# Two wide banks of tiles 26 to 30 added by GpSimd, W1's halves made earlier, and the sums of x1 of chunks 0 to 4 made later

## The chip, the cores and the metric

The kernel runs on all 8 cores of one Trainium2 chip, every core on 256 of the 2048 rows of the batch, with no exchange between them. The metric is the device time in microseconds of the slowest core.

## The reference

```python
e = jnp.stack([tbl_f[ids[:, f]] for f in range(39)], axis=1)      # 2048 x 39 x 16
x1 = relu(einsum('bhd,bmd,shm->bsd', e, e, W1) + b1)              # 128 maps
x2 = relu(einsum('bhd,bmd,shm->bsd', x1, e, W2) + b2)             # 128 maps
z = concatenate([x1.sum(-1), x2.sum(-1)], -1)                     # 2048 x 256
h = maximum(concatenate([z, dense_ctx], 1) @ W_top1 + b_top1, 0)
h = maximum(h @ W_top2 + b_top2, 0)
y = h @ W_top3
```

All of it is in float32. The 39 tables have 1,000 to 125,000 rows of 16 numbers.

## The kernel before

Every core cuts its 256 rows into 10 chunks: four of 16 rows and six of 32. A chunk's columns are its rows times the 16 positions d, so 256 or 512 columns. It also cuts them into 32 tiles of 8 rows, which have 128 (row, d) pairs each, two or four tiles to a chunk.

For a chunk, GpSimd gathers the rows of the tables, SyncE (SP) writes them out as `fields` and loads them back as shifted copies `fac`. VectorE (chunks 0 to 4) or GpSimd (chunks 5 to 9) multiplies two copies into a `pair`, seven to a chunk, which stand for all products of two fields. TensorE sums them with W1 into the PSUM bank `X1` (`contract`). For chunks 5 to 9 two of the seven are split into a high and a low half, for which the halves `w1h` and `w1l` of W1 are needed. ScalarE then makes x1 from `X1` twice (`relu_x1`): a rounded `x1h`, and the exact value back into `X1`. VectorE makes the low part `x1l` of it (`split_x1`) and sums the exact x1 over d into `z1t` (`sum_x1`).

For a tile, TensorE multiplies x1 with W2, for each of the 39 fields, in ten banks: bank 0 has three fields (384 columns), the others four (512). A bank takes three products, x1h with the high and the low part of W2 and x1l with the high part (L911, L912, L918); the last raises `bank_full`. Every field must then be scaled by the tile's x0 of that field and summed over the fields into the four `lanes` of the tile. Banks 0 to 3 are "chain" banks: VectorE scales and adds one field per instruction (`chain`, L721). Banks 4 to 9 are "wide" banks: ScalarE scales the four fields in place in PSUM (L616), and VectorE adds the bank to the lanes in one instruction (`add_wide`, L733). GpSimd sums the four lanes of a finished tile (`sum_lanes`, L489 and L491), ScalarE applies the ReLU (`relu_x2`), and TensorE sums over d (`sum_x2`).

Six banks of PSUM form a ring: `wait_consumed` lets TensorE write the bank of slot s only when slot s - 6 has been consumed. The slots of a period are written out by hand, "WCWWCWCWCW": in period p the chain banks of tile p alternate with the wide banks of tile p - 1. The last period holds only banks of tile 31. VectorE goes through the slots in `ADD_ORDER`, with the wide ones 1.5 slots late. Everything else has a slot of its own in a table (`plan`, `due`): the products of `contract`, the ReLUs, `split_x1` with `sum_x1` right behind it, `turn_x0`. GpSimd works period by period: the low pairs, the lanes of tile p - 2, gathers and pairs. In periods 29 and 30 TensorE also starts the first layer of the last network on z1 (`layer1_z1`), and the rest of that network follows the loop.

W2 comes in five pieces; ScalarE makes the high parts of them and VectorE the low parts (`w2_high`, `w2_low`), from the float32 copy `w2f`, which is not used any more afterwards. Ahead of the first gathers TensorE is kept warm with `WARM` products that nothing uses. ScalarE makes `w1h` at slot `HIGH_W1_AT` (period 4) and VectorE `w1l` at `LOW_W1_AT` (period 5). The first `contract` of a chunk waits for `z1_set` and `low_set` of the chunk before, as the bank `X1` is read until then.

## Time and profile before

| | |
|---|---|
| time, three runs | 328.56 us median, 328.56 to 332.2 |
| the profiled execution | 327.23 us |
| its span, slowest core (5) | 325.4 us; the cores have 321.4 to 325.4 |
| busy share of TensorE, VectorE, ScalarE, GpSimd | 95%, 87%, 74%, 58% |
| granted clock | 1.00 on every core |

A page describes one execution on the slowest core: busy time of each engine, the span in slices, the chain of work that ended last, and groups of instructions. PE is TensorE, PEld its weight loads, DVE VectorE, ACT ScalarE, POOL GpSimd, SP SyncE; L911 is line 911 of the kernel. A row of a stretch has its bounds, its length, the busy time of PE, PEld, DVE, ACT and POOL in this order with their instructions, the granted clock, the DMA share and GB/s. A TensorE instruction is long because it is pipelined: the distance from one start to the next tells what it costs, and not its length. That is true of short VectorE and ScalarE instructions as well, whose ends lie behind the next start.

### The profile page before, as it was taken

What the parts mean: (1) busy time and instruction counts of PE and PEld (TensorE: products, weight loads), DVE (VectorE), ACT (ScalarE), POOL (GpSimd) and SP (SyncE); (2) the same over time, 40 slices, a digit from 0 to 9 for tenths busy, and PEclk for the clock granted to TensorE, in tenths of its full rate; (3) what the DMA queues carried; (4) which work ended last, traced back from release to release, by engine and by line L of the source; (5) the groups of instructions that cost most, each with busy time, mean ns of one, the idle gap of its engine ahead of it and who ended that gap; (6) DMA issues with size and microseconds to landing.
All of it is one profiled execution on the core that took longest, in us unless ns stands there. A gap on an engine that the chain in (4) does not pass through costs nothing.

```text
span 325.4 us, 5089 instructions; the slowest of 8 cores (321.4 to 325.4 us)
## 1 busy us (share of the span) xinstructions
PE 310.5 (95%) x1358; PEld 232.5 (71%) x1358; DVE 284.5 (87%) x756; ACT 239.4 (74%) x848; POOL 189.6 (58%) x204
## 2 busy tenths in 40 slices
PE   8968979998998999899999999999999999999997
PEld 3546657786666677677777778687777776788786
DVE  3449989999998988899889898999999988999992
ACT  1236467877667877797888787978797889888971
POOL 6836765567654988978858895878273531111110
PEclk9999999999999999999999999999999999999999
DMA  6453123115018302300150015000500000000000
GB/s 161 109 179 88 28 72 78 22 26 162 5 31 235 100 5 67 116 3 5 27 156 3 7 23 159 3 7 6 164 13 0 2 2 0 0 1 3 0 0 2
DMA packets 14588, 16.82 MB, mean 52 GB/s; under 512 B 4342, under 2 KB 9557, under 8 KB 14559
## 3 DMA queue, kind: packets, MB, share of 16 engines
q1 hardware_dynamic: 11159, 15.32, 16.1%
q0 software_dynamic: 2880, 0.69, 2.7%
q10 hardware_dynamic: 520, 0.48, 0.6%
q8 instruction: 11, 0.18, 0.2%
q14 instruction: 18, 0.15, 0.2%
HBM read 15.21 MB, written 1.26 MB: 51 GB/s over the span
## 4 chain that ended last, share of the span: by engine, by line
PE 71%; DVE 19%; issue 5%; ACT 3%; POOL 0%; DVEq 0%; another core or an unknown queue 0%; POOLq 0%; ACTq 0%
PE ps L911 18%; PE ps L918 16%; PE ps L912 16%; PE ps L843 10%; DVE lanes L721 9%; DVE lanes L733 7%; PE ps L924 4%; ACT ps L616 2%; PE ps L878 1%; DVE pair L646 1%; PE ps L855 1%; PE ps L869 1%; PE ps L838 1%; PE ps L825 1%; PE ps L840 1%
## 5 line engine op out<-in xcount | busy, mean ns | idle before, releaser
L616 ACT ACTIVATE ps<-ps,x 128x128 f32<-128x128 f32 x760 | 209.1, 364 | 56.6 <-PE ps L918 46.5
L911 PE MATMUL ps<-w2h,x1h 128*128 128x512 f32 (+1 forms) x320 | 146.0, 456 | 5.7 <-DVE lanes L733 3.2
L733 DVE TENSOR_TENSOR lanes<-ps,lanes 128x512 f32<-128x512 f32 x190 | 130.3, 686 | 12.6 <-ACT ps L616 7.9
L918 PE MATMUL ps<-w2h,x1l 128*128 128x512 f32 (+1 forms) x320 | 123.7, 388 | 0.8 <-DVE x1l L670 0.4
L912 PE MATMUL ps<-w2l,x1h 128*128 128x512 f32 (+1 forms) x320 | 123.6, 386 | 0.0
L458 POOL DMA_INDIRECT emb<-table,rows x90 | 94.0, 1045 | 32.5 <-issue 20.8
L721 DVE SCALAR_TENSOR_TENSOR lanes<-ps,x,lanes 128x128 f32<-128x128 f32 x360 | 101.5, 345 | 3.6 <-PE ps L918 2.6
L911 PEld LDWEIGHTS ps<-w2h,x1h 128*128 128x128 f32 x320 | 60.2, 188 | 32.0 <-DVE lanes L733 10.7
L912 PEld LDWEIGHTS ps<-w2l,x1h 128*128 128x128 f32 x320 | 60.4, 189 | 15.3 <-issue 7.7
L489 POOL TENSOR_TENSOR lanes<-lanes 128x256 f32<-128x256 f32 x31 | 23.3, 750 | 81.8 <-DVE lanes L733 81.4
L918 PEld LDWEIGHTS ps<-w2h,x1l 128*128 128x128 f32 x320 | 60.0, 188 | 13.9 <-DVE x1l L670 0.8
L843 PE MATMUL ps<-pair,w1c 117*128 117x512 f32 (+1 forms) x120 | 48.7, 500 | 4.5 <-issue 3.5
L476 POOL TENSOR_TENSOR pair<-fac 117x512 f32<-117x512 f32 x35 | 44.4, 1289 | 0.0
L721 DVE SCALAR_TENSOR_TENSOR lanes<-ps,x,lane 128x128 f32<-128x128 f32 x128 | 38.5, 344 | 0.5 <-PE ps L918 0.2
L843 PEld LDWEIGHTS ps<-pair,w1c 117*128 117x128 f32 x120 | 21.8, 189 | 11.4 <-issue 4.9
L491 POOL TENSOR_TENSOR lanes<-lanes 128x128 f32<-128x128 f32 x31 | 14.9, 481 | 2.4
L483 POOL TENSOR_TENSOR pair_low<-pair,pair_high 117x512 fp32r<-117x512 f32 x10 | 13.0, 1298 | 5.4 <-ACT pair_high L530 5.2
L924 PE MATMUL ps<-ident 128*128 128x512 f32 x24 | 12.7, 693 | 1.5 <-POOL ident L495 1.5
L855 PEld LDWEIGHTS ps<-ones,x2r 128*128 128x128 f32 x64 | 11.8, 189 | 3.2 <-ACT x2r L547 0.7
L646 DVE TENSOR_TENSOR pair<-fac 117x256 f32<-117x256 f32 (+1 forms) x28 | 13.1, 488 | 0.7 <-DMA fac<-fields 0.7
L587 ACT CAST w2h<-w2f 128x1024 fp32r<-128x1024 f32 (+1 forms) x5 | 5.0, 1023 | 9.4 <-DMA w2f<-w 8.6
L924 PEld LDWEIGHTS ps<-ident 128*128 128x128 f32 x24 | 5.2, 224 | 8.2 <-issue 6.1
(58 smaller groups left out, 134.2 us busy)
## 6 DMA issues: line engine op xcount, KB each, us to landing
fac<-fields SPq DMA_DIRECT2D x30, 234.0 KB
w2f<-w SPq DMA_DIRECT2D x4, 512.0 KB
emb<-table,rows POOLq DMA_INDIRECT x90
fac<-fields SPq DMA_DIRECT2D x11, 117.0 KB
fields<-emb SPq DMA_DIRECT2D x18, 53.6 KB
wt1s<-wt SPq DMA_DIRECT2D x1, 768.0 KB, 6.7
wt2s<-wt SPq DMA_DIRECT2D x1, 512.0 KB, 6.9
fac<-fields ACTq DMA_DIRECT2D x4, 117.0 KB
```

What stands on the lines that cost most here:

```text
L458: pool.indirect_dma_start(out=emb[:, c * D:(c + 1) * D], out_offset=None, in_=table, in_offset=bass.IndirectOffsetOnAxis(ap=rows[:, c:c + ...
L476: pool.tensor_tensor(pair[:, e, 0:n], fac[:, u, g, 0:n], fac[:, u, f, 0:n], ALU.mult).then_inc(pair_set, 1)
L489: pool.tensor_tensor(own[:, 0:2, :], own[:, 0:2, :], own[:, 2:4, :], ALU.add).then_inc(halved, 1)
L616: act.activation(lane, lane, ACT.Copy, scale=x0[:, t, m:m + 1]).then_inc(scaled, 1)
L646: dve.tensor_tensor(pair[:, e, 0:n], fac[:, u, g, 0:n], fac[:, u, f, 0:n], ALU.mult).then_inc(first_pair_set, 1)
L721: dve.scalar_tensor_tensor(out=own[:, lane, :], in0=bank(s)[:, b * S:(b + 1) * S], scalar=x0[:, t, m:m + 1], in1=before, op0=ALU.mult, op1 ...
L733: dve.tensor_tensor(own, bank(s), own, ALU.add).then_inc(added, 1)
L843: mm = pe.matmul(ps[:, X1, 0:n], w1c[:, e, :], pair[:, e, 0:n], start=first, stop=last)
L911: pe.matmul(dst, part_of_x1(x1h, t), w2h[:, w], start=True, stop=False)
L912: pe.matmul(dst, part_of_x1(x1h, t), w2l[:, w], start=False, stop=False)
L918: pe.matmul(dst, part_of_x1(x1l, t), w2h[:, w], start=False, stop=True).then_inc(bank_full, 1)
L924: pe.matmul(ps[:, at, 0:copies * P], ident[:, :], moving, start=True, stop=True)
```

## The change

Three things are changed.

- In tiles 26 to 30 the wide banks 5 and 8 become "side" banks. ScalarE scales their four fields not in place but into one of six buffers of 512 columns in `w2f` (`sided`), and TensorE may use the PSUM bank again when that is done. GpSimd adds the two buffers, waits for VectorE's other adds of the tile, adds the sum to the lanes (`joined`), and then sums the lanes as before. A buffer that is used a second time waits for the `joined` of the tile that had it.
- `w1h` is made by ScalarE right behind the first two pieces of W2 and `w1l` by VectorE ahead of the first pairs; `WARM` is 10 instead of 11.
- For chunks 0 to 4 the exact x1 goes to columns 0 to 1535 of `w2f`, where it stays, instead of back to `X1`. `split_x1` and `sum_x1` read it there. The five sums move from behind their split to slot 5 of periods 17, 18, 19, 21 and 22. The first `contract` of chunks 1 to 5 waits for `x1_set` (ScalarE) instead of `z1_set` and `low_set` (VectorE). The second ReLU waits for the low part of the pieces of W2 that it overwrites, and no longer for the first.

```diff
+SIDE_BANKS = {t: [5, 8] for t in range(NT - 6, NT - 1)}
+SIDE_AT = ROW0[FIRST] * D
+SIDES = 6
...
 def wide_of(t):
-    return WIDE if t < NT - 1 else LAST_WIDE
+    return [n for n in WIDE if n not in side_of(t)] if t < NT - 1 else LAST_WIDE
...
-WARM = 11
+WARM = 10
...
-HIGH_W1_AT, LOW_W1_AT = SLOT0[4], SLOT0[5]
...
-    plan("split_x1", ats[-1] + (1 if q + 1 < FIRST else 2), q + 1)
-
+    split = ats[-1] + (1 if q + 1 < FIRST else 2)
+    plan("split_x1", split, q + 1)
+    if q + 1 >= FIRST:
+        plan("sum_x1", split, q + 1)
+
+
+for q, t in enumerate([17, 18, 19, 21, 22]):
+    plan("sum_x1", SLOT0[t] + 5, q)
...
+        def whole_x1(q):
+
+
+            at = ROW0[q] * D
+            return w2f[:, at:at + cols(q)] if q < FIRST else ps[:, X1, 0:cols(q)]
...
+        def side(k):
+
+            at = SIDE_AT + k % SIDES * BANK * S
+            return w2f[:, at:at + BANK * S]
...
+            def add_sides(t):
+                own = lanes[:, t % SETS, :, :].rearrange("p l s -> p (l s)")
+                first, n = sides_through(t - 1), len(side_of(t))
+                pool.wait_ge(sided, sides_through(t) * LANES)
+                for k in range(first + 1, first + n):
+                    wait(pool, joined, k - 1)
+                    pool.tensor_tensor(side(first), side(first), side(k), ALU.add).then_inc(joined, 1)
+                pool.wait_ge(added, wides_through(t))
+                wait(pool, joined, first + n - 1)
+                pool.tensor_tensor(own, own, side(first), ALU.add).then_inc(joined, 1)
+
             def sum_lanes(t):
                 own = lanes[:, t % SETS, :, :]
-                pool.wait_ge(added, (t + 1) * NW)
+                if side_of(t):
+                    add_sides(t)
+                    pool.wait_ge(joined, sides_through(t))
+                else:
+                    pool.wait_ge(added, wides_through(t))
...
                 act.activation(x1h[:, u, 0:n], ps[:, X1, 0:n], ACT.Relu, bias=b1c[:, :]).then_inc(high_set, 1)
-                act.wait_ge(high_set, q + 1)
-                act.activation(ps[:, X1, 0:n], ps[:, X1, 0:n], ACT.Relu, bias=b1c[:, :]).then_inc(x1_set, 1)
+                if q < FIRST:
+                    act.wait_ge(w2_low, pieces_under(q))
+                else:
+                    act.wait_ge(high_set, q + 1)
+                act.activation(whole_x1(q), ps[:, X1, 0:n], ACT.Relu, bias=b1c[:, :]).then_inc(x1_set, 1)
...
             for i in range(EARLY_PIECES):
                 high_w2(i)
+            act.wait_ge(w1_sum, 1)
+            for h, e in enumerate(HALVES):
+                act.copy(w1h[:, h, :], w1c[:, e, :]).then_inc(w1_high, 1)
...
-                if s == HIGH_W1_AT:
-                    act.wait_ge(w1_sum, 1)
-                    for h, e in enumerate(HALVES):
-                        act.copy(w1h[:, h, :], w1c[:, e, :]).then_inc(w1_high, 1)
-                if n in wide_of(t):
+                if n in side_of(t):
+                    k = side_step(t, n)
+                    act.wait_ge(bank_full, s + 1)
+                    act.wait_ge(w2_low, PIECES)
+                    if k >= SIDES:
+
+                        act.wait_ge(joined, sides_through(tile_of_side(k - SIDES)))
+                    for b in range(LANES):
+                        m = FIELD0[n] + b
+                        act.activation(side(k)[:, b * S:(b + 1) * S], bank(s)[:, b * S:(b + 1) * S], ACT.Copy,
+                                       scale=x0[:, t, m:m + 1]).then_inc(sided, 1)
+                elif n in wide_of(t):
...
-                dve.tensor_tensor(x1l[:, u, 0:n], ps[:, X1, 0:n], x1h[:, u, 0:n].bitcast(F32),
+                dve.tensor_tensor(x1l[:, u, 0:n], whole_x1(q), x1h[:, u, 0:n].bitcast(F32),
...
-                dve.tensor_reduce(z1t[:, ROW0[q]:ROW0[q] + CHUNK_ROWS[q]],
-                                  ps[:, X1, 0:cols(q)].rearrange("p (r d) -> p r d", d=D), AX.X, ALU.add).then_inc(z1_set, 1)
+                dve.tensor_reduce(z1t[:, ROW0[q]:ROW0[q] + CHUNK_ROWS[q]], whole_x1(q).rearrange("p (r d) -> p r d", d=D),
+                                  AX.X, ALU.add).then_inc(z1_first_set if q < FIRST else z1_set, 1)
...
                 low_w2(i)
+            low_w1()
             for e in range(KT):
                 multiply_first(e)
             low_w2(EARLY_PIECES)
             split_x1(0)
-            sum_x1(0)
...
+                elif n in side_of(t):
+                    pe.wait_ge(sided, (side_step(t, n) + 1) * LANES)
...
                 if first:
-                    wait(pe, z1_set, q)
-                    wait(pe, low_set, q)
+
+                    if q <= FIRST:
+                        wait(pe, x1_set, q)
+                    else:
+                        pe.wait_ge(z1_set, q - FIRST)
+                        pe.wait_ge(low_set, q)
```

## Rows read from the trace of the kernel before

**Rows 1.** The page's first line.

```profile
span 325.4 us, 5089 instructions; the slowest of 8 cores (321.4 to 325.4 us)
```

**Rows 2.** Busy time by stretch: its length, each engine, granted clock, DMA.

```profile
140.00:268.00 128.00, 127.85 (x552) 97.94 (x551) 118.26 (x319) 107.78 (x390) 87.05 (x91) 1.00 0.13 37
...
277.09:308.52 31.43, 31.14 (x145) 24.41 (x145) 30.59 (x86) 26.85 (x101) 4.79 (x8) 1.00 0.00 1
```

**Rows 3.** Chain that ended last: start us, us, what it ran over.

```profile
102.82 2.15 ACT ps L616 x8
...
302.31 0.61 DVE lanes L733
302.96 0.50 PE ps L911
...
313.42 0.89 PE ps L869 x8
...
317.11 0.99 PE ps L878 x8
```

**Rows 4.** Timeline of TensorE, 268 to 314: start us, us, instruction, idle before.

```profile
275.05 0.40 PE L918 MATMUL ps<-w2h,x1l 128*128 128x512 f32 x1
276.12 0.50 PE L911 MATMUL ps<-w2h,x1h 128*128 128x512 f32 x1 [0.67 <-DVE lanes L733]
276.45 0.40 PE L912 MATMUL ps<-w2l,x1h 128*128 128x512 f32 x1
...
292.85 0.39 PE L911 MATMUL ps<-w2h,x1h 128*128 128x512 f32 x1
...
293.53 0.38 PE L911 MATMUL ps<-w2h,x1h 128*128 128x384 f32 x1
...
310.82 0.50 PE L911 MATMUL ps<-w2h,x1h 128*128 128x512 f32 x1
```

**Rows 5.** Groups of instructions: count, busy us, mean ns; first row 108 to 131.

```profile
L733 DVE TENSOR_TENSOR lanes<-ps,lanes 128x512 f32<-128x512 f32 x16 | 11.0, 685 | 1.1 <-ACT ps L616 0.8
...
L733 DVE TENSOR_TENSOR lanes<-ps,lanes 128x512 f32<-128x512 f32 x190 | 130.3, 686 | 12.6 <-ACT ps L616 7.9 <-issue 0.5
...
L616 ACT ACTIVATE ps<-ps,x 128x128 f32<-128x128 f32 x760 | 209.1, 364 | 56.6 <-PE ps L918 46.5 <-issue 9.6
...
L539 ACT ACTIVATE x1h<-ps,b1c 128x512 fp32r<-128x512 f32 x6 | 4.3, 712 | 0.0
...
L541 ACT ACTIVATE ps<-ps,b1c 128x512 f32<-128x512 f32 x6 | 4.0, 662 | 0.2
```

**Rows 6.** Timeline of TensorE and GpSimd, 60 to 126.

```profile
62.22 0.50 PE L911 MATMUL ps<-w2h,x1h 128*128 128x512 f32 x1 [0.63 <-DVE lanes L733]
...
103.28 0.50 PE L911 MATMUL ps<-w2h,x1h 128*128 128x512 f32 x1 [0.70 <-DVE lanes L733]
...
104.75 0.72 POOL L489 TENSOR_TENSOR lanes<-lanes 128x256 f32<-128x256 f32 x1 [3.46 <-DVE lanes L733]
...
122.30 1.31 POOL L483 TENSOR_TENSOR pair_low<-pair,pair_high 117x512 fp32r<-117x512 f32 x1
...
123.66 0.50 PE L838 MATMUL ps<-pair_high,w1h 117*128 117x512 f32 x1
```

**Rows 7.** Timeline of VectorE, 79 to 81.

```profile
79.68 0.42 DVE L674 TENSOR_REDUCE z1t<-ps 128x16 f32<-128x256 f32 x1
80.01 1.12 DVE L721 SCALAR_TENSOR_TENSOR lanes<-ps,x,lanes 128x128 f32<-128x128 f32 x4
```

**Rows 8.** Waits on core 0: who waited for whom, us in total, times, longest.

```profile
ACT fac L570 <- PE ps L937: 2.2, 3, 1.7
...
DVE pair L646 <- DMA fac<-fields: 0.8, 2, 0.6
```

**Rows 9.** Instructions of line L702: ns, shortest, median, longest.

```profile
L702 DVE TENSOR_TENSOR w1l<-w1c,w1h x2: 283/419/555, 73.3 to 73.5; 117x128 fp32r<-117x128 f32 x2
```

**Rows 10.** Timeline of TensorE on core 4, from 9.83.

```profile
9.83 5.31 PE L924 MATMUL ps<-ident 128*128 128x512 f32 x12
```

More of the change, by code:

```diff
@@ L64 @@
 NF = sum(FIELD0[n + 1] - FIELD0[n] for n in CHAIN)
-NW = len(WIDE)
 LAST_CHAIN = [0, 1, 2, 3, 4, 5]
@@ L79, with side_of @@
 LAST_PERIOD = [4, 6, 7, 5, 8, 9]
+SIDE_BANKS = {t: [5, 8] for t in range(NT - 6, NT - 1)}
+SIDE_AT = ROW0[FIRST] * D
+SIDES = 6
+def side_of(t):
+    return SIDE_BANKS.get(t, [])
 def chain_of(t):
@@ L107 @@
 LAG = 1.5
-ADD_ORDER = sorted(range(NS), key=lambda s: s + (LAG if SLOTS[s][1] in wide_of(SLOTS[s][0]) else 0))
+ADD_ORDER = sorted(range(NS), key=lambda s: s + (0 if SLOTS[s][1] in chain_of(SLOTS[s][0]) else LAG))
 PIECES = 5
@@ L327, in cin_kernel @@
         low_set = sem("low_set")
+        z1_first_set = sem("z1_first_set")
         z1_set = sem("z1_set")
@@ L330, in cin_kernel @@
         scaled = sem("scaled")
+        sided = sem("sided")
+        joined = sem("joined")
         chained = sem("chained")
@@ L356, in piece, with pieces_under @@
             return slice(FIELD0[i * PIECE_BANKS] * S, FIELD0[(i + 1) * PIECE_BANKS] * S)
+        def whole_x1(q):
+            at = ROW0[q] * D
+            return w2f[:, at:at + cols(q)] if q < FIRST else ps[:, X1, 0:cols(q)]
+        def pieces_under(q):
+            return sum(FIELD0[i * PIECE_BANKS] * S < ROW0[q] * D + cols(q) for i in range(PIECES))
         def halves_before(q, e):
@@ L380, in wide_step, with wides_through, side_step, sides_through @@
         def wide_step(t, n):
-            return t * NW + wide_of(t).index(n)
+            return wides_through(t - 1) + wide_of(t).index(n)
+        def wides_through(t):
+            return sum(len(wide_of(i)) for i in range(t + 1))
+        def side_step(t, n):
+            return sides_through(t - 1) + side_of(t).index(n)
+        def sides_through(t):
+            return sum(len(side_of(i)) for i in range(t + 1))
+        def tile_of_side(k):
+            return min(t for t in range(NT) if sides_through(t) > k)
+        def side(k):
+            at = SIDE_AT + k % SIDES * BANK * S
+            return w2f[:, at:at + BANK * S]
         def wides_before(t, n):
@@ L386, in wides_before @@
             some = sum(i in wide_of(t) for i in order[:order.index(n)])
-            return t * NW + some if some else 0
+            return wides_through(t - 1) + some if some else 0
         def chains_before(t, n):
@@ L767, in _ @@
                     chain(s, t, n)
-                else:
+                elif n in wide_of(t):
                     add_wide(s, t, n)
@@ L771, in _ @@
                     low_w2(PIECES - 1)
-                if k == LOW_W1_AT:
-                    low_w1()
                 for i, e in due("multiply", k):
@@ L777, in _ @@
                     split_x1(i)
+                for i in due("sum_x1", k):
                     sum_x1(i)
             own = lanes[:, (NT - 1) % SETS, :, :]
-            dve.wait_ge(added, (NT - 1) * NW + len(LAST_WIDE))
+            dve.wait_ge(added, wides_through(NT - 1))
             dve.tensor_tensor(own[:, 0:2, :], own[:, 0:2, :], own[:, 2:4, :], ALU.add).then_inc(last_sum, 1)
@@ L970, in _ @@
                         pe.wait_ge(mlp_in, 16 * MLP_LOADS)
-                        pe.wait_ge(z1_set, NQ)
+                        pe.wait_ge(z1_first_set, FIRST)
+                        pe.wait_ge(z1_set, NQ - FIRST)
                     layer1_z1(0, m)
```

## The prediction

> **What bounds the kernel now.** The page's first line gives core 5's span, 325.4 us [rows 1]; the profiled execution took 327.23, so 1.8 us lie around the span. The median of the shown runs is 328.56, 1.33 above that execution: I make the sum against 327.23 and move the result up by 1.33.
>
> Next comes the busy time by stretch [rows 2]; the granted clock is 1.00, the upper of the two levels, in both rows. From 140 to 268 us TensorE is busy 127.85 of 128 us: it is the bound there, and VectorE has 9.7 us idle. In the four tile periods from 277.09 both are busy 97% or more of 31.43 us, so busy time does not tell which of them waits.
>
> The chain of waits does [rows 3]: until 302.96 it runs over VectorE's wide adds (as at 302.31), then goes to TensorE, and ends over TensorE's products of the last layers. TensorE's own starts say how much is lost [rows 4]. A bank that waits for nothing takes 0.68 us (292.85 to 293.53), so a tile of ten banks, one of them shorter, takes 6.7, and with its small row-sum products some 6.9 us; the four periods took 31.43 / 4 = 7.9. The difference sits in single banks. At 276.12 the first product starts 0.84 after it could (276.12 - 275.05 = 1.07, less the usual 0.23), and the second follows after 0.33 instead of 0.23: 0.95 us in all. From 276.12 to 310.82 I count nine such banks, 0.95 and eight of 0.2 to 0.4, together 3.1 us. Each waits until VectorE has added the bank six slots before. The rest of the difference (tiles 29 and 30) is the first layer's products, which TensorE has to do anyway.
>
> **The change, part by part.**
>
> *Two wide banks to GpSimd.* Per tile VectorE loses the adds of banks 5 and 8, 0.61 us each to the next start [rows 3], so 30.59 / 4 = 7.65 us [rows 2] become 6.4, below TensorE's 6.9. TensorE cannot go faster than its starts, so the 3.1 us of waits are the ceiling. ScalarE now writes those two banks to SBUF. The trace has no such 128x128 row; nearest are the two ReLUs of 512 columns, 0.712 us into SBUF and 0.662 into PSUM [rows 5]: the price is 0 to +0.05 per instruction. I take 0, because eight scalings in a row take 2.15 us [rows 3], so one starts every (2.15 - 0.36) / 7 = 0.26 though it is 0.364 long [rows 5]: a longer end hides behind the next start. ScalarE then needs 24 x 0.26 plus one ReLU, 6.5 us per tile; with +0.05 on eight of the 24 it is 6.9. That is just under TensorE's 6.9, or equal to it. GpSimd gets two adds of 128x512 per tile. Nearest is its subtraction of 117x512, 1.31 us [rows 6]: 2.6 us per tile, in periods of 7 us in which it has little else (4.79 busy in four periods [rows 2]). A tile's sum is 2.6 us later for it, and its ReLU stands a whole period behind. Only tile 30's is near: it is taken after the loop, behind which TensorE has 3.7 us of products that don't need it (313.42 to 317.11 [rows 3]). Without that cover it would cost up to 2.6. New in ScalarE's queue is a wait for a side buffer to come free; it is for the sums of three tiles before, two periods done. Behind it would stand all scalings. This part gives 1.2 us if ScalarE takes over as the bound, and 3.1 at most; I take 2.7, near the ceiling, because a few short waits may stay.
>
> *x1 of chunks 0 to 4 in SBUF, its sums moved.* What counts is where VectorE gets a gap. A sum of 256 columns takes 0.33 to the next start (79.68 to 80.01 [rows 7]), one of 512 twice that, 0.6. Three of TensorE's early waits for VectorE, from 62.22 to 103.28 [rows 6], are worth 0.9 to 1.1 each, counted as above. The sum of chunk 2 stands ahead of the first, that of chunk 3 ahead of the second, that of chunk 4 ahead of the third. The first two give 0.33 each. The third would give 0.6, but it runs into GpSimd, which works without a pause from 104.75 until it has made a low pair at 122.30 + 1.31 = 123.61; TensorE takes it at 123.66 [rows 6]. What TensorE gains at 103 it waits longer there, so I count 0.1. The sums of chunks 0 and 1 stand at places where VectorE soon waits for others anyway (one of the two DMA waits of [rows 8] follows chunk 1's): 0.1 for both. Together 0.9, from 0.4 to 2.0 (all five through, 4 x 0.33 + 0.6 = 1.9, and a second start saved).
>
> The five sums come back in tiles 17 to 22: 1.9 us of VectorE against 9.7 idle in 128 [rows 2]. Some may push a bank that TensorE wants: a loss of 0.2, between 0 and 1.9.
>
> *W1's halves ahead.* VectorE's two subtractions, 283 and 555 ns [rows 9], leave tile 5. The first product of chunk 4, right behind, waits for its DMA already (the second of the two waits of [rows 8]), so the relief mostly becomes a longer wait: gain 0.1, from 0 to 0.8. In the start-up they and ScalarE's two copies stand ahead of the first fields, for which ScalarE waits 2.2 us [rows 8]: nothing, and up to 0.8 lost if the fields were there earlier.
>
> *WARM 11 to 10.* The last warm-up products run straight into the picks on core 4 (twelve starts in 5.31 us, 0.43 each [rows 10]); two starts less are 0.86. Other cores wait for the gathers there, and the slowest decides: gain 0.1, from 0 to 0.86.
>
> **The sum.** 2.7 + 0.9 - 0.2 + 0.1 + 0.1 = 3.6 us; 327.23 - 3.6 = 323.6, and 1.33 up for the median 324.9. I say 325.0.
>
> **The rivals.**
> A. ScalarE becomes the bound of the last tiles. For it: it is at 26.85 / 31.43 = 85% already, and must also make x1, x2 and the copy of z2 in order. Against it: 6.5 against 6.9, as long as writing to SBUF costs no start. The tail gives 1.2 instead of 2.7: 326.5. Chance 0.17.
> B. The early relief comes through in full, and the tail too: 2.0 + 0.8 + 3.1 + 0.86 - 0.2 = 6.6, so 322.0, at the 2% bound (321.99). Against it: the DMA and GpSimd places above. Chance 0.13, half of it beyond the bound.
> C. The moved sums fall on TensorE's path in tiles 16 to 23: 1.4 lost instead of 0.2, 326.2. Chance 0.12.
> D. GpSimd's new adds stop VectorE's work in SBUF. If each of the ten stopped it for its 1.3 us, VectorE would have 6.4 + 2.6 = 9.0 us per tile instead of 7.65, and five tiles would lose 6.7 instead of gaining 2.7: 334.4, slower than before. The tail breaks even where an add stops VectorE for 0.6 us. Against it: the wide add takes 685 ns from 108 to 131, where GpSimd hardly pauses, and 686 over all [rows 5]. Chance 0.03.
> E. The splits of x1 of chunks 0 to 4, now with both operands in SBUF, meet GpSimd's sums. For it: of two equal subtractions with both operands in SBUF one took 555 ns and one 283 [rows 9]. If four were stopped for half a GpSimd operation of 1.31 each, 2.6 us would go: 327.6. Against it: the splits seldom meet the sums. Chance 0.05.
>
> The Trainium skill, page "SBUF — State Buffer", section "Who interferes with whom", has a rule for D and E: a VectorE instruction with two inputs in SBUF contends with a GpSimd one that reads SBUF, one with at most one such input does not. By that rule D is out and E stays open, and the trace agrees (685 against 686; 555 against 283).
>
> **How the numbers follow.** My forecast, 323.8 to 326.2, has 0.50, A 0.17, B 0.13, C 0.12, E 0.05, D 0.03. A change of under about 2% can't be told from none here. B's further half gives 0.07 for faster, D 0.02 for slower (a part of it stays under 335.1), and the rest is the same. The range, 322.3 to 327.4, takes in A, C and half of B, and leaves out E, D and B's other half.
>
> **What would show it.** Right: in the last tiles TensorE's waits for wide adds go from 3.1 us to under 0.7 and the four periods from 31.4 to about 29; ScalarE's starts stay 0.25 apart; GpSimd shows ten adds of 1.3 us. The waits at 62.22 and the next shrink by 0.33 each, the one at 103.28 shrinks by 0.6 and a wait for the low pair grows in its place. In tiles 17 to 22 TensorE stays as full as now. Wrong: VectorE's adds over 0.69 us in the tail, ScalarE without pauses there, or TensorE waiting over 0.5 us per tile between 180 and 235.

## The result, and the profile after

The changed kernel took 322.99 us (median of four runs, 322.0 to 325.16) beside 328.56 for the kernel before; the recorded ratio, which is not the quotient of these two medians (0.983), is 0.9855, with an interval of 0.9809 to 0.9901. Run again on another occasion beside the experiments it gave a ratio of 0.9872 (0.9826 to 0.9918). So by these ratios it is 1.3 to 1.5% faster, inside the 2% of "within"; 322.99 is 2.0 us under the 325.0 that was forecast. Ratios, and medians and shares of core spans, are here and below of the runs in the faster of two states in which the same kernel is seen to run.

The page of the profiled execution (322.0 us, slowest core 3): span, busy time, the chain by engine, and five groups with their count, busy time, mean ns and idle time before.

```profile
span 320.2 us, 5094 instructions; the slowest of 8 cores (317.0 to 320.2 us)
...
PE 307.3 (96%) x1356; PEld 232.8 (73%) x1356; DVE 278.1 (87%) x746; ACT 239.2 (75%) x848; POOL 203.7 (64%) x214
...
PE 81%; DVE 5%; ACT 4%; issue 4%; DMA 3%; POOL 2%; DVEq 0%; ACTq 0%
...
L685 ACT ACTIVATE ps<-ps,x 128x128 f32<-128x128 f32 x720 | 198.1, 363 | 52.1 <-PE ps L992 42.2
...
L802 DVE TENSOR_TENSOR lanes<-ps,lanes 128x512 f32<-128x512 f32 x180 | 122.9, 683 | 14.0 <-ACT ps L685 9.8
...
L533 POOL TENSOR_TENSOR w2f<-w2f 128x512 f32<-128x512 f32 x5 | 6.5, 1291 | 15.7 <-ACT w2f L676 15.7
...
L676 ACT ACTIVATE w2f<-ps,x 128x128 f32<-128x128 f32 x40 | 11.8, 409 | 1.7 <-PE ps L992 1.7
```

L802 is the wide add (L733 before): ten fewer, and each as long as before (683 against 686 ns [rows 5]). L685 is the scaling in place, L676 the new one into SBUF: it is 409 ns long against 363. L533 is GpSimd's add of two side banks; its five joining adds (L536) take 1,295 ns each.

Busy time by stretch, columns as in [rows 2]; the second row holds the same four periods, 28 to 31:

```profile
140.00:268.00 128.00, 127.52 (x551) 97.74 (x550) 119.60 (x323) 107.04 (x385) 85.30 (x89) 1.00 0.14 37
274.16:304.01 29.85, 29.79 (x145) 24.97 (x145) 26.72 (x79) 26.85 (x102) 15.19 (x17) 1.00 0.00 1
```

The four periods went from 31.43 to 29.85 us. VectorE fell from 30.59 to 26.72 of busy time and no longer fills them; TensorE does, with 0.06 us idle. The chain that ended there over wide adds [rows 3] now runs over TensorE alone from 273.20 to 317.46 us; what follows are two short steps of VectorE in the last layer (0.36 and 0.28 us) and TensorE's products between them.

TensorE's timeline at the joint of periods 27 and 28, where its last delays of these periods stand:

```profile
272.68 0.39 PE L992 MATMUL ps<-w2h,x1l 128*128 128x512 f32 x1
273.20 0.50 PE L985 MATMUL ps<-w2h,x1h 128*128 128x512 f32 x1
273.53 0.39 PE L986 MATMUL ps<-w2l,x1h 128*128 128x512 f32 x1
...
274.46 0.40 PE L992 MATMUL ps<-w2h,x1l 128*128 128x512 f32 x1
274.92 0.41 PE L985 MATMUL ps<-w2h,x1h 128*128 128x384 f32 x1
```

The bank at 273.20 starts 0.52 after the product before it in place of 0.23, and its second product after 0.33: counted as the prediction did, 0.39. That at 274.92 is worth 0.31. The other seven of the nine late banks of before are gone, 3.1 us became 0.7.

Where the rest came from is read by stages. They are cut at the ends of the third product of a bank (L918, now L992) that closes a period; each number is the median over the eight cores of one profile, in us. "Start" is the first such product, "end" what follows the last; period 0, four banks, takes 1.5 us in every kernel and has no column. The experiments stand in the same table.

```
                start    p1   2-3   4-5   6-7  8-11 12-15 16-23 24-26 27-32   end   span
before          23.06 13.11 19.45 18.31 22.61 37.89 34.29 69.17 25.74 45.16 11.97 322.41
changed         22.76 12.99 19.33 17.89 22.11 37.34 34.29 69.48 25.74 42.38 11.84 318.53
changed again   23.62 12.97 19.53 17.87 22.36 37.29 34.29 69.51 25.73 42.38 11.83 319.90
side banks only 22.92 13.11 19.98 18.31 22.60 37.81 34.29 69.17 25.74 42.39 11.84 321.41
no side banks   22.71 12.99 19.48 17.89 22.25 37.32 34.28 69.51 25.73 45.15 11.97 321.99
sums at split   22.97 13.14 19.38 18.21 22.52 37.84 34.29 69.18 25.74 42.38 11.83 319.60
W1 late         22.67 12.98 19.87 18.00 22.13 37.29 34.29 69.50 25.73 42.38 11.83 318.86
WARM 11         22.97 12.98 19.66 17.89 22.17 37.29 34.28 69.50 25.75 42.38 11.83 318.36
WARM 8          22.99 12.99 19.77 17.87 22.35 37.24 34.29 69.50 25.74 42.38 11.84 318.72
two more adds   22.63 13.04 19.55 17.88 22.17 37.27 34.29 69.51 25.73 42.39 11.83 318.38
one side bank   23.16 13.01 19.60 17.89 22.39 37.30 34.29 69.51 25.74 43.18 11.83 320.57
three banks     22.56 12.99 19.43 17.90 22.60 37.32 34.29 69.50 25.73 42.09 11.84 318.82
gathers ahead   22.99 13.28 18.95 18.00 21.58 37.24 34.29 69.51 25.73 42.38 11.83 318.81
both edits      22.95 12.97 19.73 18.11 21.57 37.21 34.28 69.18 25.73 42.38 11.84 317.63
```

From period 12 on a stage repeats from core to core and run to run within 0.1 us. Periods 8 to 11 spread from 37.1 to 38.8 over the cores, but their medians repeat within 0.13 in kernels with the same sums; up to period 7 a stage depends on when gathered rows land. There the medians of single stages do not add up; periods 1 to 11 taken as one go from 111.47 to 110.32, and that number lies between 110.1 and 111.0 in kernels that differ from the changed one only in WARM or in the side banks. Before against changed: 2.78 us come from periods 27 to 32, 1.15 from periods 1 to 11, 0.3 from the start (which is no more than its scatter: 22.6 to 23.6 with the same ten warming products) and 0.13 from the end, and 0.31 is given back in periods 16 to 23. That is 4.05; the medians of the spans differ by 3.9.

### The profile page after: what moved, and what is told of

It reads as the page before. It is cut to its first block, busy times and chain, and to the rows that moved or that the text cites. A ratio compares the mean times of both kernels' runs of the same rounds, so it can differ in the third digit from the quotient of the medians.

```text
span 320.2 us, 5094 instructions; the slowest of 8 cores (317.0 to 320.2 us)
## 1 busy us (share of the span) xinstructions
PE 307.3 (96%) x1356; PEld 232.8 (73%) x1356; DVE 278.1 (87%) x746; ACT 239.2 (75%) x848; POOL 203.7 (64%) x214
## 4 chain that ended last, share of the span: by engine, by line
PE 81%; DVE 5%; ACT 4%; issue 4%; DMA 3%; POOL 2%; DVEq 0%; ACTq 0%
PE ps L985 22%; PE ps L992 19%; PE ps L986 19%; PE ps L917 12%; ACT ps L685 3%; DVE lanes L790 2%; POOL emb L499 2%; DVE lanes L802 2%; PE ps L929 1%; PE ps L952 1%; DMA fac<-fields 1%; PE ps L1011 1%; DMA emb<-table,rows 1%; PE ps L895 1%; PE ps L943 1%
## 5 line engine op out<-in xcount | busy, mean ns | idle before, releaser
L685 ACT ACTIVATE ps<-ps,x 128x128 f32<-128x128 f32 x720 | 198.1, 363 | 52.1 <-PE ps L992 42.2
L802 DVE TENSOR_TENSOR lanes<-ps,lanes 128x512 f32<-128x512 f32 x180 | 122.9, 683 | 14.0 <-ACT ps L685 9.8
L992 PE MATMUL ps<-w2h,x1l 128*128 128x512 f32 (+1 forms) x320 | 123.7, 387 | 0.7 <-DVE x1l L739 0.5
L499 POOL DMA_INDIRECT emb<-table,rows x90 | 95.3, 1059 | 28.3 <-issue 22.1
L992 PEld LDWEIGHTS ps<-w2h,x1l 128*128 128x128 f32 x320 | 60.0, 188 | 13.9 <-DVE x1l L739 0.8
L533 POOL TENSOR_TENSOR w2f<-w2f 128x512 f32<-128x512 f32 x5 | 6.5, 1291 | 15.7 <-ACT w2f L676 15.7
L998 PE MATMUL ps<-ident 128*128 128x512 f32 x22 | 11.9, 697 | 1.5 <-POOL ident L551 1.5
L676 ACT ACTIVATE w2f<-ps,x 128x128 f32<-128x128 f32 x40 | 11.8, 409 | 1.7 <-PE ps L992 1.7
```

The costliest lines, as they stand in the source:

```text
L499: pool.indirect_dma_start(out=emb[:, c * D:(c + 1) * D], out_offset=None, in_=table, in_offset=bass.IndirectOffsetOnAxis(ap=rows[:, c:c + ...
L685: act.activation(lane, lane, ACT.Copy, scale=x0[:, t, m:m + 1]).then_inc(scaled, 1)
L802: dve.tensor_tensor(own, bank(s), own, ALU.add).then_inc(added, 1)
L992: pe.matmul(dst, part_of_x1(x1l, t), w2h[:, w], start=False, stop=True).then_inc(bank_full, 1)
```

## The experiments

**The two halves.** First the side banks alone, on the kernel before:

```diff
+SIDE_BANKS = {t: [5, 8] for t in range(NT - 6, NT - 1)}
...
 WARM = 11
...
 HIGH_W1_AT, LOW_W1_AT = SLOT0[4], SLOT0[5]
...
     plan("split_x1", split, q + 1)
     plan("sum_x1", split, q + 1)
```

> The kernel before with the side banks of tiles 26 to 30 alone. The stages are counted by the ends of the last product of the periods, as the median of the eight cores; between before and after, periods 27 to 32 went from 45.16 to 42.38 us and all the others together gave 1.1 us. Theory: the two parts are independent, and the side banks alone take 2.8 us out of the last periods: 42.4 us there, every other stage within 0.15 of the kernel before (periods 16 to 23 at 69.2), and a time of about 325.8, a ratio near 0.991. Rival: the last periods are shorter also because the early relief leaves the gathers and the lanes further ahead when they begin; then this kernel needs 43.5 us or more there.

Measured: a ratio of 0.9921 (0.9867 to 0.9975), periods 27 to 32 at 42.39, periods 16 to 23 at 69.17. Periods 2 and 3 are 0.5 us longer than before, outside the 0.15 that was expected: on three cores the granted clock fell there, and they took 21.6 to 22.0 us. Then the rest alone:

```diff
-SIDE_BANKS = {t: [5, 8] for t in range(NT - 6, NT - 1)}
+SIDE_BANKS = {}
```

> The changed kernel without its side banks: the early halves of W1, the kept x1, the moved sums and WARM stay. Theory: the last periods take what they took before (45.2 us), the early periods keep their gain (periods 4 to 11 shorter by 1.4 us in sum, periods 16 to 23 longer by 0.3), and the time is about 1.1 us under the kernel before, some 327.4. Rival: the early gain is only handed on to a later wait, and without the side banks the end comes where it came before: 328.4 or more.

Measured: periods 27 to 32 at 45.15, the early stages as in the changed kernel, but a ratio of 0.9994 (0.995 to 1.0039). So the side banks act in the last periods and the rest in the early ones and in periods 16 to 23, and both first theories hold there. The time does not follow, and 327.4 was missed (328.2): the median over all core spans fell by 1.3 us (323.2 to 321.9), that of each run's slowest core did not (326.30 to 326.35). Whether the changed kernel gives more than the two halves was asked next:

> The changed kernel once more, on the chip of the next three. In the runs of the two halves the median over all cores' spans went from 323.2 us to 320.25 (side banks alone) and to 321.9 (early parts alone): 2.95 and 1.3 us. Theory: the two add, so the median core needs 319.0 (4.25 less), and the time, which is that of the slowest core, comes out at 324 to 326, a ratio near 0.989. Rival: the two together give more than their sum, as the first four runs had it (median core 318.1, time 323.0, ratio 0.9855).

Measured: 0.9872, median core 319.05 against 322.9, so 3.85 us where the halves give 2.95 + 1.3 = 4.25. By the median core the two add, within 0.4 us. By the time they give more together (0.9872, where 0.9921 x 0.9994 is 0.9915), but by less than the intervals are wide, so that rival is not settled.

**What bounds the last periods.** Banks per tile for GpSimd, one and three in place of two:

```diff
-SIDE_BANKS = {t: [5, 8] for t in range(NT - 6, NT - 1)}
+SIDE_BANKS = {t: [8] for t in range(NT - 6, NT - 1)}
```

> The changed kernel with one side bank (bank 8) in place of two in tiles 26 to 30: VectorE keeps one more wide add of 0.68 us a tile, GpSimd does one add less. Theory: in the last periods TensorE's waits for wide adds were 3.14 us before, 0.63 a tile, so one bank takes away nearly all of what VectorE is late, and the second little: periods 27 to 32 at 42.5 to 43.3 us. Rival: VectorE is the bound through all of these periods, the gain is shared evenly by the two banks, and one gives 43.8 us.

```diff
-SIDE_BANKS = {t: [5, 8] for t in range(NT - 6, NT - 1)}
+SIDE_BANKS = {t: [5, 7, 8] for t in range(NT - 6, NT - 1)}
```

> The changed kernel with three side banks (5, 7 and 8) in tiles 26 to 30. Theory: with two banks TensorE is busy throughout in periods 29 to 32 and waits 0.71 us in 27 and 28, so a third bank gives 0.3 us at the most: 42.1 to 42.4 us for periods 27 to 32. Rival: ScalarE's scalings into SBUF are longer than those into PSUM (409 ns against 363) and GpSimd's third add makes the joining add late, and the periods become longer, 42.8 us or more.

The same four periods on core 0, with one bank and with three:

```profile
271.86:301.76 29.90, 29.84 (x146) 24.91 (x145) 28.36 (x82) 26.73 (x101) 9.99 (x12) 1.00 0.00 1
```

```profile
270.44:299.98 29.54, 29.54 (x146) 25.07 (x145) 24.73 (x76) 26.85 (x102) 20.34 (x21) 1.00 0.00 1
```

Periods 27 to 32 take 45.16, 43.18, 42.38 and 42.09 us with none, one, two and three banks: 1.98, 0.80 and 0.29 us per step. One bank gave 1.98 of the 2.78 us: the first theory held, though the second bank was worth more than "little". With three, TensorE is busy in every one of the 29.54 us of the four periods, and one late bank of 0.4 us is left ahead of them, in period 27. The whole is 3.07, close to the 3.1 us that the prediction had read as the ceiling. ScalarE's 12 side scalings a tile did not make it the bound.

**Whether GpSimd's adds disturb VectorE.** Two more adds of two operands in SBUF per tile, into a buffer that nothing reads:

```diff
+            def again(k):
+                wait(pool, spared, spares[0])
+                pool.tensor_tensor(spare[:, :], side(k), side(k + 1), ALU.add).then_inc(spared, 1)
+                spares[0] += 1
...
+                again(first)
+                again(first)
                 for k in range(first + 1, first + n):
+                    wait(pool, spared, spares[0])
                     wait(pool, joined, k - 1)
                     pool.tensor_tensor(side(first), side(first), side(k), ALU.add).then_inc(joined, 1)
```

> The changed kernel with two more 128x512 adds by GpSimd in each of tiles 26 to 30, into a buffer that nothing reads, so that GpSimd is busy with SBUF operands for 2.6 us more of a period. Theory: GpSimd's adds do not slow VectorE's (one operand in PSUM) and end in time, so periods 27 to 32 stay at 42.4 us and a wide add at 683 ns. Rival: the adds contend, each by 0.05 us or more with the four wide adds beside them, and periods 27 to 32 become 43 us or longer; or the joining add ends later and x2r with it, which would show as ScalarE or TensorE waiting for tile sums in these periods.

Groups of this kernel's core 0: VectorE's wide add from 281 us on, and GpSimd's extra adds.

```profile
L814 DVE TENSOR_TENSOR lanes<-ps,lanes 128x512 f32<-128x512 f32 x17 | 11.7, 687 | 1.8 <-ACT ps L697 1.3
```

```profile
L533 POOL TENSOR_TENSOR spare<-w2f 128x512 f32<-128x512 f32 x10 | 12.9, 1290 | 7.7 <-ACT w2f L688 7.1
```

12.9 us more of GpSimd leave the wide add at 687 ns and the periods at 42.39 us. They did meet: over the eight cores 163 wide adds of the last periods lay for at least half their length under an add of GpSimd, with a mean of 686 ns and none over 693; the 29 that met none have 682. The contention rival falls.

**Which early edit brought what.** The sums of chunks 0 to 4 back behind their splits, x1 still in SBUF:

```diff
-    if q + 1 >= FIRST:
-        plan("sum_x1", split, q + 1)
-for q, t in enumerate([17, 18, 19, 21, 22]):
-    plan("sum_x1", SLOT0[t] + 5, q)
+    plan("sum_x1", split, q + 1)
...
             split_x1(0)
+            sum_x1(0)
```

> The changed kernel with x1 of chunks 0 to 4 in SBUF as changed, but its sums behind the splits as before. Theory: the sums are what lay on the path at the joints of the early chunks: periods 4 and 5 give back 0.33 us, periods 6 and 7 0.3 and periods 8 to 11 0.5, and periods 16 to 23 return from 69.48 to 69.17; 0.8 us longer in all. Rival: the early gain is from ScalarE writing x1 to SBUF in place of the PSUM bank, which lets the split start earlier; then periods 4 to 11 keep most of it and only periods 16 to 23 change, 0.3 shorter in all.

Measured: periods 4 and 5 give back 0.33 us, periods 8 to 11 0.5, periods 6 and 7 some 0.2 to 0.4, and periods 16 to 23 return to 69.18. Over periods 1 to 11 as one it is 0.67 (110.99 against 110.32), within what that number scatters. Single waits are clearer. On core 5, counted as the prediction counts them, TensorE's three early waits are worth 0.90, 1.11 and 0.98 us before, 0.81, 1.09 and 0.99 with the sums at the split, and 0.48, 0.78 and 0.40 in the changed kernel. So the sums carry the early gain, and x1's new place by itself hardly any. The joint at which chunk 2's x1 is split, on core 5: first VectorE and TensorE with the sum there, then the same places of the changed kernel.

```profile
56.57 0.45 DVE L734 TENSOR_TENSOR x1l<-w2f,x1h 128x256 fp32r<-128x256 f32 x1
56.95 0.41 DVE L738 TENSOR_REDUCE z1t<-w2f 128x16 f32<-128x256 f32 x1
57.28 1.11 DVE L785 SCALAR_TENSOR_TENSOR lanes<-ps,x,lanes 128x128 f32<-128x128 f32 x4
...
58.10 0.40 PE L988 MATMUL ps<-w2h,x1l 128*128 128x512 f32 x1
59.04 0.50 PE L981 MATMUL ps<-w2h,x1h 128*128 128x512 f32 x1 [0.53 <-DVE lanes L797]
```

```profile
56.06 0.45 DVE L739 TENSOR_TENSOR x1l<-w2f,x1h 128x256 fp32r<-128x256 f32 x1
56.43 1.11 DVE L790 SCALAR_TENSOR_TENSOR lanes<-ps,x,lanes 128x128 f32<-128x128 f32 x4
...
57.59 0.40 PE L992 MATMUL ps<-w2h,x1l 128*128 128x512 f32 x1
58.19 0.50 PE L985 MATMUL ps<-w2h,x1h 128*128 128x512 f32 x1 [0.21 <-DVE lanes L802]
```

The sum takes 0.33 (56.95 to 57.28), and TensorE's wait behind it is 0.32 longer (0.53 against 0.21).

W1's halves where they were before, and one warming product more or two fewer:

```diff
+HIGH_W1_AT, LOW_W1_AT = SLOT0[4], SLOT0[5]
...
-            act.wait_ge(w1_sum, 1)
...
-            low_w1()
...
+                if k == LOW_W1_AT:
+                    low_w1()
```

> The changed kernel with W1's halves made where they were made before (inside tiles 1 and 2), all else as changed. Theory: the halves cost ScalarE and VectorE 0.3 to 0.5 us wherever they stand, and at the first product of chunk 4 VectorE waits for the fields' transfer anyway, so the end comes within 0.3 us of the changed kernel; the wait for the transfer there is shorter again (about 0.2 us in place of 0.5 to 1.1), and periods 2 to 5 are longer by 0.1 to 0.4. Rival: the early halves are what freed the early periods; then periods 2 to 7 give back 0.9 us or more.

```diff
-WARM = 10
+WARM = 11
```

> The changed kernel with one more warming product. Theory: the eleventh product lies in time in which TensorE would wait anyway for the first tile's operand, so the start (to the end of tile 0's first chain) stays within 0.15 us of the changed kernel's 22.8. Rival: the warming products stand on the path to the first product, and the start is longer by the length of one, 0.4 us or more.

```diff
-WARM = 10
+WARM = 8
```

> The changed kernel with 8 warming products in place of 10. Of eight cores the earliest first product of the third kind (the one that stands for the start) came at 21.85 to 22.19 us in the seven profiles with 10 and at 22.34 to 22.43 in the three with 11. Theory: each warming product lies on the path on a core whose gathers land in time, at about 0.25 us, so with 8 the earliest core starts at 21.4 to 21.7. Rival 1: the start is bounded by W2's scaled piece and the first x1, and stays at 22.0. Rival 2: with two fewer TensorE's granted clock is lower in the first products, and the start is later, 22.5 or more.

With W1 late (the slots lie in periods 4 and 5, not in tiles 1 and 2) periods 4 and 5 take 0.11 us more and no other stage changes by more than the scatter of the early stages. What the early halves do is seen at the first pair of chunk 4: ahead of it VectorE is idle for 0 to 0.23 us on the eight cores with W1 late, and for 0.03 to 1.24 in the changed kernel. The relief does go into that wait. The medians of the start say nothing on WARM (one product shows as two records, 24 before and 22 now): they lie between 22.6 and 23.6 with ten. The earliest core of a profile is steadier: 22.34 to 22.43 in the three profiles with eleven warming products, 21.62 to 22.26 (median about 22.1) in the ten with ten, 22.00 with eight. One less gained some 0.3 us on the earliest core, which is neither the 0.15 nor the 0.4 that was expected; with eight it stays at 22.0, as the first rival had it. Why the slowest core starts late (25.4 to 29.3 us in nine of the fourteen profiles) was not tested.

**What holds the early relief.** Waits of VectorE on core 0 of the changed kernel between 36 and 80 us, in all, times, longest:

```profile
DVE pair L715 <- DMA fac<-fields: 1.9, 2, 1.1
```

In [rows 8] the same two waits, ahead of the first pairs of chunks 2 and 4, are 0.8 in all; the one of chunk 4 went from 0.15 to 1.13. Right behind it the granted clock fell (78.6 to 82.0 us), and periods 6 and 7 took 24.59 us on this core, 21.67 to 22.91 on the others; but core 1 waited 1.24 and did not fall. What comes behind such a wait was found in the kernel with side banks only: core 4 (323.3 us) and core 5 (318.9), stretches around the first pair of chunk 4, the granted clock third from last.

```profile
76.00:80.00 4.00, 2.10 (x8) 0.96 (x6) 3.06 (x9) 2.61 (x12) 1.56 (x2) 0.94 0.66 197
80.00:84.00 4.00, 3.74 (x7) 2.32 (x8) 3.90 (x9) 1.70 (x7) 2.25 (x3) 0.50 0.00 0
84.00:88.00 4.00, 4.00 (x14) 2.90 (x13) 3.09 (x8) 1.11 (x4) 2.33 (x3) 0.70 0.06 6
```

```profile
76.00:80.00 4.00, 2.82 (x10) 1.74 (x11) 4.00 (x11) 2.85 (x12) 1.13 (x1) 1.00 0.60 168
80.00:84.00 4.00, 4.00 (x17) 2.75 (x16) 3.90 (x11) 2.08 (x8) 3.38 (x4) 1.00 0.04 2
```

On core 4 VectorE's first pair waited 0.94 us for its fields, TensorE worked 2.10 of 4 us, and the clock went to the lower of its two levels (0.50, so 1.2 GHz): seven products in 4 us where core 5, 2.82 busy just before, kept 1.00 and did 17. Periods 6 and 7 took 26.35 us on core 4, 22.56 on core 5. Two cores that differ in this wait may differ in more; moving the gathers ahead should take the wait away, and the fall with it:

```diff
-EARLY_GATHERS = 12
-PER_PERIOD = [4] + [5] * 7 + [2, 4, 3, 2] + [4, 3, 2, 2] * 5
+EARLY_GATHERS = 14
+PER_PERIOD = [4] + [6] * 3 + [4, 3, 4, 4] + [2, 4, 3, 2] + [4, 3, 2, 2] * 5
```

> The changed kernel with 14 gathers ahead of tile 0 in place of 12, and 6 in periods 1 to 3 in place of 5, so that the last gather of chunk 4 comes first in period 4 and not fourth (4 us earlier). Theory: the relief of W1's halves is held at the first product of chunk 4 by the fields' transfer, and the cores on which that wait is long are those whose granted clock falls there (core 4 of the kernel with side banks alone: wait 0.94 us, clock 0.50 for 4 us behind it, period pair 26.4 us in place of 22.5) and set the time. With the fields early that wait is gone: periods 6 and 7 take 21.7 us or less on every core, none of them falls in clock there, the median core gains about 0.7 us and the slowest one 2 us, so 321 to 322. Rival 1: GpSimd's six gathers a period hold up its sums and the product waits for something else: no gain. Rival 2: the clock falls elsewhere, since the hole is from the split and the sum as much as from the transfer: the median gains, the time not.

Measured by its profile: periods 6 and 7 take 21.38 to 21.83 us on all eight cores, no core waits there for fields and none falls in clock there. The theory holds at its place. But period 1 took 13.5 to 15.5 us on four cores, with a median of 12.97 to 12.99 in the changed kernel; there TensorE waits 0.8 to 1.2 us for chunk 1's `flat`. That the two further gathers ahead of tile 0 cost this is likely and not shown: with 12 the same wait stands on single cores (0.85 us and 13.52 on core 4 of the changed kernel). The slowest core's span was 323.3 us beside 323.9; six runs gave 323.67 to 355.0 us and no ratio, so the 321 to 322 us that were forecast did not come. So the last kernel keeps the 12 early gathers, takes six in periods 1 to 3, and moves the sums that cost 0.31 us in periods 16 to 23:

```diff
-for q, t in enumerate([17, 18, 19, 21, 22]):
+for q, t in enumerate([14, 18, 18, 22, 26]):
...
-PER_PERIOD = [4] + [5] * 7 + [2, 4, 3, 2] + [4, 3, 2, 2] * 5
+PER_PERIOD = [4] + [6] * 3 + [5, 4, 4, 4] + [2, 4, 3, 2] + [4, 3, 2, 2] * 5
```

Which sum it was is seen in the changed kernel, core 3, VectorE and TensorE:

```profile
204.15 1.11 DVE L790 SCALAR_TENSOR_TENSOR lanes<-ps,x,lanes 128x128 f32<-128x128 f32 x4
205.19 0.40 DVE L743 TENSOR_REDUCE z1t<-w2f 128x16 f32<-128x256 f32 x1
205.51 0.68 DVE L802 TENSOR_TENSOR lanes<-ps,lanes 128x512 f32<-128x512 f32 x1
...
206.34 0.41 PE L985 MATMUL ps<-w2h,x1h 128*128 128x384 f32 x1 [0.37 <-DVE lanes L802]
```

The third of the five sums stands ahead of the wide add at 205.51, for which TensorE waits; period 20 took 9.15 us in place of 8.82, and no other period with a sum changed.

> The changed kernel with two edits: the sums of chunks 0 to 4 moved from tiles 17, 18, 19, 21, 22 to periods 14, 18, 18, 22 and 26, in which VectorE was busy for 84 to 93% only, and six gathers in periods 1 to 3 in place of five, the 12 ahead of tile 0 left as they are. Theory: the sum behind the split of chunk 6 (205.19 us) is what periods 16 to 23 lost, so they return to 69.17 us; the fields of chunk 4 land before they are wanted, so periods 6 and 7 take 21.4 to 21.9 us on every core and no core falls in clock there; the median core needs 317.7 us, 0.7 to 1.0 less than the changed kernel, and the time is about 323, a ratio near 0.983. Rival: the time is set by cores whose start is late (28.8 us on core 3 of the changed kernel's last profile), which neither edit touches; then the median core gains and the time stays at 324 to 325. Rival 2, for the sums: any period pays for a sum, and periods 12 to 26 stay at 129.5 us in sum.

Measured: a ratio of 0.9812 (0.9767 to 0.9857), median core 317.5 against 322.8 for the kernel before. Its six runs took 321.25 to 327.26 us; the two longest, 326.33 and 327.26, are not in the ratio, and the median of all six is 323.47. Periods 16 to 23 are back at 69.18 and periods 12 to 26 at 129.2, so a sum in a period with room is free; periods 6 and 7 take 21.24 to 21.61 us on all cores. It beats both kernels by its median core, and the changed one by 0.6% in the ratio, though the two intervals overlap and the two were run on different occasions. Its slowest core was one with a late start (27.65 us), as the rival had it.

## Why the prediction was right, and where it was not

The forecast of "within 2%" held, and 325.0 lies within the intervals of both measurements (0.9826 to 0.9918 of 328.6 is 322.9 to 325.9; 0.9809 to 0.9901 of 328.56 is 322.3 to 325.3), above three of the first four runs. By its terms:

- **Side banks, 2.7 forecast, 2.78 measured.** The mechanism was right: TensorE becomes the bound, with 0.7 us of waits left, just short of the "under 0.7" that was to show it. One number under it was wrong: the four periods were to take about 29 us and took 29.85. The 3.1 us are spread over six periods, and 0.6 each of what was gained lie in periods 27 and 32, outside the four.
- **ScalarE, rival A.** Scalings into SBUF are 46 ns longer (409 against 363), within the bound of 0 to 0.05 that the two ReLUs gave, and hide behind the next start as argued:

```profile
283.69 1.19 ACT L676 ACTIVATE w2f<-ps,x 128x128 f32<-128x128 f32 x4
284.69 1.20 ACT L685 ACTIVATE ps<-ps,x 128x128 f32<-128x128 f32 x4
```

  Four take 1.00 to the next start, 0.25 each. The Trainium skill calls PSUM the faster destination of the two (page "ScalarE: Activation LUTs", section "Step-by-step: what each stage is for"); the rows agree for the length, not for the distance of the starts. In periods 31 and 32 ScalarE is busy for 98 and 99%, without TensorE waiting for it.
- **Early sums, 0.9 forecast, 1.2 measured at the three waits of core 5 (0.7 as one stretch, 1.05 to 1.23 as the sum of periods 4 to 11); the step on chunk 4 failed.** The three waits shrank by 0.33, 0.31 and 0.59, as the prediction said of the waits themselves. But for chunk 4 the prediction said that what TensorE gains at 103 us it would wait longer for GpSimd's low pair, and counted 0.1; periods 8 to 11 gained 0.55. On core 5, in the kernel with the sums at the split and in the changed one, VectorE's split of chunk 4, GpSimd's dense stretch from its first sum of lanes to the low pair, and TensorE taking it:

```profile
96.54 0.70 DVE L734 TENSOR_TENSOR x1l<-w2f,x1h 128x512 fp32r<-128x512 f32 x1
...
100.36 0.73 POOL L540 TENSOR_TENSOR lanes<-lanes 128x256 f32<-128x256 f32 x1 [2.84 <-DVE lanes L797]
...
117.93 1.31 POOL L519 TENSOR_TENSOR pair_low<-pair,pair_high 117x512 fp32r<-117x512 f32 x1
...
119.29 0.50 PE L908 MATMUL ps<-pair_high,w1h 117*128 117x512 f32 x1
```

```profile
95.77 0.70 DVE L739 TENSOR_TENSOR x1l<-w2f,x1h 128x512 fp32r<-128x512 f32 x1
...
98.99 0.73 POOL L545 TENSOR_TENSOR lanes<-lanes 128x256 f32<-128x256 f32 x1 [2.24 <-DVE lanes L802]
...
116.56 1.30 POOL L524 TENSOR_TENSOR pair_low<-pair,pair_high 117x512 fp32r<-117x512 f32 x1
...
117.92 0.50 PE L912 MATMUL ps<-pair_high,w1h 117*128 117x512 f32 x1
```

  The stretch starts 1.37 us earlier and ends 1.37 earlier; 0.77 of it stood already at the split (96.54 against 95.77), and 0.60 is chunk 4's sum. Its start is released by a wide add of VectorE that stands behind the sum, which [rows 6] had said of 104.75 as well (`<-DVE lanes`): without the sum GpSimd moves forward with TensorE. TensorE still waits 0.4 us for the low pair (0.27 ahead of its first product and 0.11 behind), and no longer than with the sums at the split.
- **Moved sums, 0.2 forecast, 0.31 to 0.34 measured**, all from one of the five; rival C (1.4) did not come. The bound given for it, TensorE waiting over 0.5 us in a tile, was passed once, with 0.62 in period 20.
- **W1's halves, 0.1 forecast, 0.1 measured.** The relief turned into a longer wait for the fields of chunk 4, as said (1.13 on core 0 against 0.23 with W1 late).
- **WARM, 0.1 forecast**, some 0.3 on the earliest core, nothing seen on the slowest.
- **Rival B** (322.0) did not come: the tail gave 2.78 and not 3.1, and periods 1 to 11 gave 1.15 where B had 2.8 for them.
- **Rivals D and E.** D fell by the extra adds. E could not show: on none of the eight cores did one of the five splits lie over an add or a product of GpSimd (more than half lay over a gather that it was issuing). Durations (shortest, median, longest) of the splits out of SBUF and of W1's two subtractions, on core 3:

```profile
L739 DVE TENSOR_TENSOR x1l<-w2f,x1h x5: 412/424/703, 23.3 to 98.4; 128x256 fp32r<-128x256 f32 x4, 128x512 fp32r<-128x512 f32 x1
```

```profile
L771 DVE TENSOR_TENSOR w1l<-w1c,w1h x2: 282/282/283, 13.6 to 13.8; 117x128 fp32r<-117x128 f32 x2
```

  The subtraction that took 555 ns [rows 9] while GpSimd summed lanes takes 282 at its new place. The Trainium skill's rule on two inputs in SBUF (page "SBUF — State Buffer", section "Who interferes with whom") agrees with both: 555 against 282 for two such inputs, 683 to 687 for one. But not every instruction of the first kind became longer: on each of the eight cores of the kernel before both subtractions lay over that sum of lanes, and only the second did (546 to 555 ns, the first 276 to 284).

By the stages the median core of these two profiles gained 3.9 to 4.05 us, against 3.6 forecast: 0.1 more in the tail, 0.1 at the end, 0.15 more in periods 1 to 11 (1.15 against 0.9 + 0.1), 0.2 more in the start, which is scatter, and 0.1 more given back. The time moved by 4.2 to 5.6. The difference is the slowest core: on the second occasion the median over core spans fell by 3.85 us, and that of each run's slowest core by 4.55 (326.8 to 322.25). The prediction followed one trace whose core 5 had a start-up of its own, and carried the 1.33 us to the median as a constant, while the metric is drawn anew in each run from eight cores. What the slowest core does stood in none of its terms; that 325.0 is inside both intervals, each 3 us wide, is in that part luck.

## What to carry to other kernels

Where two engines are full, the start-to-start distance of the one behind says how much can be gained by relieving the other: 3.1 us read, 3.07 reached with a third bank, with one wait of 0.4 left. Before a gain is written off against a later wait, look at what releases the work that is late there: if it hangs on the same engine, it moves too. A step that is moved into slack belongs in a stretch where its engine has idle time before the next thing that somebody waits for; the mean idle time of 128 us did not show that one of five places had none.

## What the runs showed that was not expected

The slowest core is mostly one whose clock fell. In 38 runs of the kernel before 27% of the core spans have a mean granted clock under 1, and in 33 of the 38 the slowest core is one of them; their median is 325.4 us, that of the others 322.6. In the timed kernels of the experiments the two differ by 2.1 to 3.6 us (changed, second time: 321.25 against 318.25). That difference holds the wait ahead of a fall as well as the fall, and the runs do not part them.

In the traces of the kernels with 12 early gathers the falls ahead of the last layers stand at four places: the start (19 to 30 us), period 1 (32 to 36, on one core each of two kernels), the first pairs of chunk 2 (43 to 48) and of chunk 4 (78 to 88). At chunk 4 the wait for late gathered rows was seen, in the rows of core 4 above; for the other places it is likely and not shown. The Trainium skill, page "TensorE: Matmul & The Clock Gate", section "HAM oscillation — how this bites in real kernels", describes a wait for a DMA after which TensorE starts again at the lower level; the rows of core 4 agree in that order, though TensorE was not idle throughout, with 2.10 of 4 us busy and then 0.50.

With the gathers of chunk 4 ahead (both edits) no core fell at the place of chunk 4 in the profile; the other places stay. The share of its core spans with a lower clock is 16%, but 23% over all six of its runs, so a gain in that share is not shown. That the share of 27% is the same in the kernel with the early parts alone (30%) fits its unchanged time, but what a single early edit does to it is not settled by these runs.
